# Diagonals of six groups made block by block on VectorE, with both subtractions of those groups on GpSimd

## Chip, core and metric

One NeuronCore of a Trainium2 chip runs the whole kernel. The metric is device microseconds of one execution. TensorE (PE) multiplies matrices, VectorE (DVE) and GpSimd (POOL) work elementwise on SBUF, ScalarE (ACT) does the copies with a scale and the activation functions, and SyncE (SP) issues the DMAs. Each engine runs its own instruction list in order, and they meet at semaphores.

## What is computed

The reference is a gated block with two layers, x being 2 x 256 tokens of 512 columns:

```python
x = x + tanh(g_xattn) * (fake_quant(layernorm(x)) @ fake_quant(ctx))
X   = quant_dequant_fp8(bf16(layernorm(x)))
W0d = quant_dequant_fp8(W0)          # 1792 x 512
W1d = quant_dequant_fp8(W1)          # 512 x 1792
D   = gelu(X @ W0d.T + bias0)        # 512 x 1792, cast to bf16
E   = quant_dequant_fp8(D) @ W1d.T + bias1
x   = x + tanh(g_ffn) * bf16(E)

def quant_dequant_fp8(x):            # per row, per block of 128 columns
    scale = max(amax(abs(block)), 1e-4) / 448
    return fp8_e4m3(block / scale) * scale
```

So every block of 128 x 128 of W0, X, W1 and D is scaled by its rows' maxima, rounded to fp8, scaled back and transposed, since the matrix products need the columns on the partitions.

## The kernel before

`plan` cuts the 166 blocks of 128 x 128 into 25 groups: groups 0 to 4, 7 and 8 are two row tiles of W0 each (8 blocks), 5 and 6 are the 512 tokens of X (8 blocks each), 9 to 16 are W1 in turns of 8 and 6 blocks, and 17 to 24 are D in turns of 8 and 6. A group has two units (of 4 and 4, or 4 and 2 blocks), and a unit fills one PSUM bank when it is transposed.

A group g goes through these steps, each a helper of one engine:

- `amax(g)` on DVE (line 431): the maximum of each row in each block. `floor_amax(g)` (line 440) applies the floor and a shift and writes `amf`, `invert(g)` (line 447) makes the reciprocals.
- `divide(g)` on DVE (line 458): z = x * 448 / amax, in f32, into one of five buffers `ZZ`.
- `large(g)` on ACT (line 657): big = 128 z as fp16.
- `subtract(g)` (line 331 on POOL, line 468 on DVE): tt = z - big, one instruction for each unit of 4 blocks (512 columns) or 2 blocks (256 columns). The sum of tt and big is z rounded to fp8. `SLICES[g]` says how many of the two units POOL takes; DVE takes the rest where g is in `ON_DVE`.
- `diagonals(g)` on POOL (line 321): one `affine_select` spreads the group's scales `amf` to diagonal matrices `diag`, 8 or 6 of them of 128 x 128.
- `turn(g)` on PE (lines 808 and 809): for each block tt times diag plus big times diag. This transposes the block and multiplies it by its scale in one go.
- `move(g)` on ACT (line 675): PSUM to the operand tiles `w0t`, `xt`, `w1t`, `dt_`.

PE's list has, behind `turn(g)`, the products of the first layer that are due (`first`, 16 jobs, lines 822 and 831), whose results go through `gelu` on ACT (line 680) to become D, and from group 18 on `second(g - 1)`, the second layer's products (lines 844 and 848).

The order on each engine is written by hand. In the main loop DVE does, for each g from 6: amax(g+3), invert(g+2), divide(g+1), floor_amax(g+3), and then subtract(g) if g is in `ON_DVE`. POOL does, for each g from 5, diagonals(g) and then its part of subtract(g). ACT does large(g+1), move(g-1), and the gelus of group g-1. Rings bound how far the engines may drift apart: four buffers each for `tt`, `big` and `diag`, five for z, and eight for `amf`.

`ON_DVE` holds 5, 6, 8, 11, 13, 15, 19, 21, 22, 23 and 24. For the last three DVE subtracts both units, for the others only the second; POOL subtracts the first. The groups 8, 11, 13, 15, 19 and 21 are the six that the change touches.

Of the kernel before, what the change touches and what calls it, by code (L numbers as in the profile page):

```python
# [5 lines left out]
ALU = mybir.AluOpType  # L6
# [19 lines left out]
BUFS = 4  # L26
AMS = 8
# [31 lines left out]
def gated_ffn(nc, x, ctx_in, g_xattn, g_ffn, s1, z1, s2, z2, W0, bias0, W1, bias1, out):  # L59
# [11 lines left out]
    groups, units = plan(HC, IC, TT)  # L71
    G = len(groups)
    first_unit = [sum(len(u) for u in units[:g]) for g in range(G + 1)]
    D0 = next(g for g in range(G) if groups[g][0] == "d")
    XG = [g for g in range(G) if groups[g][0] == "x"]
# [10 lines left out]
    jobs_at = {g: [n for n in range(len(JOBS)) if n * len(slots) // len(JOBS) == g - slots[0]] for g in slots}  # L86


    LAST = G - 3
    ON_DVE = XG + [g for g in range(XG[1] + 2, LAST) if groups[g][3] == QW and (g - XG[1]) % 8 != 3] + list(range(LAST, G))  # L90
    SLICES = [(0 if g >= LAST else 1) if g in ON_DVE else 2 for g in range(G)]
    dve_before = [sum(len(units[k]) - SLICES[k] for k in ON_DVE if k < g) for g in range(G)]

# [11 lines left out]
    with ExitStack() as ctx:  # L105
        def sb(name, shape, dt):
            return ctx.enter_context(nc.sbuf_tensor(name, shape, dt))

        def sem(name):
            return ctx.enter_context(nc.semaphore(name))  # L110
# [12 lines left out]
        ident = sb("ident", [P, P], BF16)  # L123
# [28 lines left out]
        amf = sb("amf", [P, AMS, QW], F32)  # L152
# [4 lines left out]
        diag = sb("diag", [P, BUFS, QW, P], BF16)  # L157
# [60 lines left out]
        amax_ready = sem("amax_ready")  # L218
# [5 lines left out]
        t_pool = sem("t_pool")  # L224
        t_dve = sem("t_dve")
        diag_ready = sem("diag_ready")
        tr_done = sem("tr_done")
        op_ready = sem("op_ready")
        f1_done = sem("f1_done")
# [69 lines left out]
        @block.gpsimd  # L299
        def _(pool):  # L300
            pool.memset(ones[:, :], 1.0).then_inc(const_ready, 1)
            pool.memset(scale_row[:, :], FP8_MAX * FP8_MAX).then_inc(const_ready, 1)
            pool.memset(pick[:, 0:SUM_ROW], 0.0)
            pool.memset(pick[:, SUM_ROW:SUM_ROW + 1], 1.0)
            pool.memset(pick[:, SUM_ROW + 1:], 0.0).then_inc(const_ready, 1)
            pool.memset(ident[:, :], 0.0).then_inc(ident_step, 1)
            pool.wait_ge(ident_step, 1)
            pool.affine_select(out=ident[:, :], in_=ident[:, :], compare_op=ALU.not_equal, fill=1.0, base=0,
                               pattern=[[-1, P]], channel_multiplier=1).then_inc(const_ready, 1)
            pool.memset(lh[:, :, :].bitcast(F32), PAIR).then_inc(const_ready, 1)  # L310

            def diagonals(g):

                n = groups[g][3]
                pool.wait_ge(amax_ready, g + 1)
                if g >= BUFS:
                    pool.wait_ge(tr_done, first_unit[g - BUFS + 1])
                src = amf[:, g % AMS, 0:n].unsqueeze(2).broadcast_to((P, n, P))  # L320
                pool.affine_select(out=diag[:, g % BUFS, 0:n, :], in_=src, compare_op=ALU.is_equal, fill=0.0,  # L321
                                   base=0, pattern=[[0, n], [-1, P]], channel_multiplier=1).then_inc(diag_ready, 1)

            def subtract(g):

                if SLICES[g]:
                    pool.wait_ge(big_ready, g + 1)
                c = 0
                for _, _, _, w in units[g][:SLICES[g]]:
                    cols = slice(c * P, (c + w) * P)  # L330
                    pool.tensor_tensor(tt[:, g % BUFS, cols], ZZ[g % len(ZZ)][:, cols], big[:, g % BUFS, cols],  # L331
                                       ALU.subtract).then_inc(t_pool, 1)
                    c += w

            def divide(g):

                n = groups[g][3]
                k = POOL_Z.index(g)
                pool.wait_ge(scale_ready, g + 1)
                pool.tensor_scalar(qp[:, k, 0:n], qp[:, k, 0:n], FP8_MAX, None, ALU.mult).then_inc(qp_step, 1)  # L340
                pool.wait_ge(qp_step, k + 1)
                r = qp[:, k, 0:n].unsqueeze(2).broadcast_to((P, n, P))
                pool.tensor_tensor(ZZ[g % len(ZZ)][:, 0:n * P].rearrange("p (c e) -> p c e", e=P),
                                   source(g).rearrange("p (c e) -> p c e", e=P), r, ALU.mult).then_inc(zp_ready, 1)

            diagonals(0)
            subtract(0)
            diagonals(1)
            divide(1)
            diagonals(2)  # L350
            divide(2)
            diagonals(3)
            subtract(1)
            subtract(2)
            diagonals(4)
            subtract(3)
            subtract(4)
            for g in range(XG[0], G):
                diagonals(g)
                subtract(g)  # L360

        @block.vector
        def _(dve):
# [70 lines left out]
            def floor_amax(g):  # L434

                n = groups[g][3]
                if g >= AMS:
                    dve.wait_ge(diag_ready, g - AMS + 1)
                dve.wait_ge(dve_step, at_amax[g])
                dve.tensor_scalar(amf[:, g % AMS, 0:n], am[:, g % AMS, 0:n], AMAX_FLOOR, F16_SHIFT,  # L440
                                  ALU.max, ALU.mult).then_inc(amax_ready, 1)
# [7 lines left out]
            def divide(g):  # L449

                n = groups[g][3]
                dve.wait_ge(scale_ready, g + 1)
                if YBUFS <= g < len(ZZ):
                    dve.wait_ge(cq_step, 2 * B)
                if g >= len(ZZ):
                    dve.wait_ge(t_pool, sum(SLICES[:g - len(ZZ) + 1]))
                r = qr[:, g % AMS, 0:n].unsqueeze(2).broadcast_to((P, n, P))
                dve.scalar_tensor_tensor(out=ZZ[g % len(ZZ)][:, 0:n * P].rearrange("p (c e) -> p c e", e=P),  # L458
                                         in0=source(g).rearrange("p (c e) -> p c e", e=P), scalar=FP8_MAX, in1=r,
                                         op0=ALU.mult, op1=ALU.mult).then_inc(z_ready, 1)  # L460

            def subtract(g):

                dve.wait_ge(big_ready, g + 1)
                c = sum(w for _, _, _, w in units[g][:SLICES[g]])
                for _, _, _, w in units[g][SLICES[g]:]:
                    cols = slice(c * P, (c + w) * P)
                    dve.tensor_tensor(tt[:, g % BUFS, cols], ZZ[g % len(ZZ)][:, cols], big[:, g % BUFS, cols],  # L468
                                      ALU.subtract).then_inc(t_dve, 1)
                    c += w  # L470
# [18 lines left out]
            dve.wait_ge(x_in[0], 16)  # L489
            spread(0)  # L490
            floor_amax(0)
            spread(1)
            invert(0)
# [98 lines left out]
            for g in range(XG[1], G):  # L592
                if g + 3 < G:
                    amax(g + 3)
                if g + 2 < G:
                    invert(g + 2)
                if g + 1 < G:
                    divide(g + 1)
                if g + 3 < G:
                    floor_amax(g + 3)  # L600
                if g in ON_DVE:
                    subtract(g)
                if g in SECOND_AT:
                    second(SECOND_AT[g])
            for i in range(TT - 1):
# [132 lines left out]
        def _(pe):  # L738
# [50 lines left out]
            def turn(g):  # L789

                q = g % BUFS
                c0 = 0
                pe.wait_ge(diag_ready, g + 1)
                for j, (_, _, _, w) in enumerate(units[g]):
                    u = first_unit[g] + j
                    if j < SLICES[g]:
                        pe.wait_ge(t_pool, sum(SLICES[:g]) + j + 1)
                    else:
                        pe.wait_ge(t_dve, dve_before[g] + j - SLICES[g] + 1)
                    bank, before = bank_of(u)  # L800
                    if before is None:
                        pe.wait_ge(d_ready, len(JOBS))
                    elif before >= 0:
                        pe.wait_ge(op_ready, before + 1)
                    for c in range(w):
                        dst = bank[:, c * P:(c + 1) * P]
                        cols = slice((c0 + c) * P, (c0 + c + 1) * P)
                        pe.matmul(dst, tt[:, q, cols], diag[:, q, c0 + c, :], start=True, stop=False)  # L808
                        last = pe.matmul(dst, big[:, q, cols], diag[:, q, c0 + c, :], start=False, stop=True)  # L809
                    last.then_inc(tr_done, 1)  # L810
                    c0 += w
# [100 lines left out]
```

## Time and profile before

The median of 3 runs is 101.11 us (101.09 to 101.25). The profiled execution took 101.35 us, with a span of 99.6 us between its first and last instruction, so 1.75 us lie outside the span.

| engine | busy us | share of the span | instructions |
|---|---|---|---|
| PE | 81.5 | 82% | 599 |
| DVE | 86.7 | 87% | 182 |
| ACT | 71.5 | 72% | 116 |
| POOL | 71.9 | 72% | 77 |

The time has three parts. Up to about 33 us the inputs come in and the first layer (attention) is done. From there to about 74 us the main loop of groups runs with DVE and POOL, and the last part, to 96 us, is a stretch in which PE has work all the time; the last results leave through ACT, DVE and a DMA. Start times in the timeline rows are in microseconds from the start of the span. The difference between two start times on one engine is what an instruction costs that engine in a row; its duration is some hundredths longer, as one instruction's end overlaps the next one's start. Where an instruction waits for a resource after it has started, its duration contains that wait.

### The profile page before, as it was taken

How to read it: one execution, taken by the hardware profiler on the slowest of the kernel's cores; microseconds unless marked ns; L12 is line 12 of the kernel's file. 1: busy time of each engine (PE TensorE's matmuls, PEld its weight loads, DVE VectorE, ACT ScalarE, POOL GpSimd, SP SyncE). 2: the span in 40 equal slices, each digit the busy share in tenths (PEclk: the TensorE clock that was granted, in tenths of full speed). 3: DMA queues.
4: the chain of work that ended last, by engine and by line, in shares of the span. 5: the costliest groups of instructions: out<-in, count | busy, mean ns of one | idle time of the engine just before them, and what ended most of it. 6: DMA issues, size and time to landing. Idle time of an engine off the chain costs nothing.

```text
span 99.6 us, 1803 instructions
## 1 busy us (share of the span) xinstructions
PE 81.5 (82%) x599; PEld 54.2 (54%) x602; DVE 86.7 (87%) x182; ACT 71.5 (72%) x116; POOL 71.9 (72%) x77
## 2 busy tenths in 40 slices
PE   0009999999999964449989989999989999999950
PEld 0004654344566613347666666666558887878730
DVE  0499999999987999999999999999958999999321
ACT  5006999999996986246999799599889676864320
POOL 6143508999999737629999999999999999910000
PEclk9999999999999999555999999999999999999997
DMA  2999999950000000000000000000000000001703
GB/s 42 330 380 313 358 385 354 407 225 0 7 0 0 0 0 0 7 0 0 0 3 0 3 0 7 0 0 0 0 0 3 7 0 0 0 0 47 266 10 105
DMA packets 5001, 8.12 MB, mean 81 GB/s; under 512 B 382, under 2 KB 2559, under 8 KB 4992
## 3 DMA queue, kind: packets, MB, share of 16 engines
q1 hardware_dynamic: 4992, 8.00, 22.9%
q8 instruction: 5, 0.08, 0.3%
q14 instruction: 4, 0.03, 0.1%
HBM read 6.95 MB, written 1.05 MB: 80 GB/s over the span
## 4 chain that ended last, share of the span: by engine, by line
POOL 32%; PE 23%; DVE 21%; issue 11%; ACT 5%; DMA 4%; SPq 0%; DVEq 0%; POOLq 0%; ACTq 0%
POOL tt L331 21%; POOL diag L321 11%; PE abank L848 7%; PE ebank L848 7%; DVE stats L377 5%; DMA xs<-in_x 4%; DVE xs L386 3%; PE tbank L808 3%; DVE sbank L431 2%; ACT cq L618 2%; PE tbank L809 2%; DVE cs L458 2%; ACT xb L646 2%; DVE zz L458 1%; PE fbank L808 1%
## 5 line engine op out<-in xcount | busy, mean ns | idle before, releaser
L321 POOL TENSOR_SCALAR_AFFINE_SELECT diag<-amf 128x1024 bf16<-128x1024 f32 (+1 forms) x25 | 26.7, 1071 | 7.7 <-DVE amf L440 7.7
L331 POOL TENSOR_TENSOR tt<-zz,big 128x512 f16<-128x512 f32 (+1 forms) x23 | 25.6, 1130 | 6.9 <-ACT big L657 6.8
L808 PE MATMUL tbank<-diag,tt 128*128 128x128 bf16 x166 | 22.9, 228 | 6.9 <-DVE tt L468 3.1
L808 PEld LDWEIGHTS tbank<-diag,tt 128*128 128x128 f16 x166 | 16.6, 102 | 13.4 <-issue 6.3
L657 ACT ACTIVATE big<-zz 128x1024 f16<-128x1024 f32 (+1 forms) x15 | 14.9, 992 | 11.2 <-DVE zz L458 11.1
L809 PE MATMUL tbank<-diag,big 128*128 128x128 bf16 x166 | 22.8, 228 | 0.0
L431 DVE TENSOR_REDUCE sbank<-w0s 128x8 f32<-128x1024 bf16 (+1 forms) x15 | 17.0, 1142 | 5.1 <-DMA w0s<-in_L_ffn_W 3.6
L809 PEld LDWEIGHTS tbank<-diag,big 128*128 128x128 f16 x166 | 17.0, 102 | 0.6 <-issue 0.3
L331 POOL TENSOR_TENSOR tt<-cs,big 128x512 f16<-128x512 f32 (+1 forms) x13 | 14.7, 1153 | 0.0
L657 ACT ACTIVATE big<-cs 128x1024 f16<-128x1024 f32 (+1 forms) x10 | 10.0, 998 | 3.5 <-DVE cs L458 3.5
L831 PE MATMUL fbank<-w0t,xt 128*128 128x512 f32 x32 | 10.4, 460 | 0.0
L431 DVE TENSOR_REDUCE sbank<-w1s 128x8 f32<-128x1024 bf16 (+1 forms) x8 | 8.7, 1081 | 0.0
L458 DVE SCALAR_TENSOR_TENSOR cs<-w0s,sbank 128x1024 f32<-128x1024 bf16 (+1 forms) x7 | 7.9, 1131 | 0.2
L675 ACT ACTIVATE w0t<-tbank 128x512 fp32r<-128x512 f32 x14 | 7.6, 598 | 0.4 <-PE tbank L809 0.4
L675 ACT ACTIVATE w1t<-tbank 128x512 fp32r<-128x512 f32 (+1 forms) x16 | 7.8, 544 | 0.0
L831 PEld LDWEIGHTS fbank<-w0t,xt 128*128 128x128 f32 x32 | 6.4, 219 | 2.4 <-issue 1.1
L831 PE MATMUL abank<-w0t,xt 128*128 128x512 f32 (+1 forms) x32 | 7.7, 363 | 0.0
L848 PE MATMUL ebank<-w1t,dt_ 128*128 128x512 f32 x28 | 7.4, 404 | 0.0
L746 PE MATMUL ebank<-cl,ident 128*128 128x512 bf16 x29 | 7.2, 379 | 0.2
L848 PE MATMUL abank<-w1t,dt_ 128*128 128x512 f32 x28 | 7.2, 402 | 0.0
L468 DVE TENSOR_TENSOR tt<-zz,big 128x512 f16<-128x512 f32 (+1 forms) x7 | 6.8, 977 | 0.0
L458 DVE SCALAR_TENSOR_TENSOR zz<-w0s,sbank 128x1024 f32<-128x1024 bf16 (+1 forms) x6 | 6.7, 1117 | 0.0
(105 smaller groups left out, 150.0 us busy)
## 6 DMA issues: line engine op xcount, KB each, us to landing
cs<-in_ctx SPq DMA_DIRECT2D x4, 512.0 KB, 6.1
w0s<-in_L_ffn_W SPq DMA_DIRECT2D x7, 256.0 KB, 7.7
w1s<-in_L_ffn_W SPq DMA_DIRECT2D x4, 448.0 KB, 9.0
xs<-in_x SPq DMA_DIRECT2D x2, 512.0 KB, 4.5
out<-xs SPq DMA_DIRECT2D x3, 256.0 KB, 2.5
out<-xs SPq DMA_DIRECT2D x2, 128.0 KB, 1.8
b1b<-in_L_ffn_bias SPq DMA_DIRECT2D x1, 128.0 KB, 7.4
prow<-in_L_xattn_x_scale SPq DMA_DIRECT2D x2, 0.0 KB
```

Source lines behind the costliest of these rows:

```text
L321: pool.affine_select(out=diag[:, g % BUFS, 0:n, :], in_=src, compare_op=ALU.is_equal, fill=0.0, base=0, pattern=[[0, n], [-1, P]], channel ...
L331: pool.tensor_tensor(tt[:, g % BUFS, cols], ZZ[g % len(ZZ)][:, cols], big[:, g % BUFS, cols], ALU.subtract).then_inc(t_pool, 1)
L431: at_amax[g] = mark(dve.tensor_reduce(am[:, g % AMS, 0:n], source(g).rearrange("p (c e) -> p c e", e=P), AX.X, ALU.max, apply_absolute_val ...
L458: dve.scalar_tensor_tensor(out=ZZ[g % len(ZZ)][:, 0:n * P].rearrange("p (c e) -> p c e", e=P), in0=source(g).rearrange("p (c e) -> p c e", ...
L468: dve.tensor_tensor(tt[:, g % BUFS, cols], ZZ[g % len(ZZ)][:, cols], big[:, g % BUFS, cols], ALU.subtract).then_inc(t_dve, 1)
L657: act.activation(big[:, g % BUFS, 0:n], ZZ[g % len(ZZ)][:, 0:n], ACT.Copy, scale=BIG).then_inc(big_ready, 1)
L675: act.activation(dst, src, ACT.Copy).then_inc(op_ready, 1)
L746: pe.matmul(bank, ident[:, :], src, start=True, stop=True)
L808: pe.matmul(dst, tt[:, q, cols], diag[:, q, c0 + c, :], start=True, stop=False)
L809: last = pe.matmul(dst, big[:, q, cols], diag[:, q, c0 + c, :], start=False, stop=True)
L831: last = pe.matmul(bank, xt[:, c, i * P:(i + 1) * P], w0t[:, c, c0 * P:(c0 + w) * P], start=False, stop=(c == HC - 1))
L848: last = pe.matmul(bank, dt_[:, i % 2, c, :], w1t[:, c, :], start=(c == 0 and i < TT - 1), stop=(c == IC - 1))
```

## The change

For the six groups of `DVE_DIAG` (8, 11, 13, 15, 19, 21), POOL no longer makes the diagonals, and DVE no longer subtracts the second unit. POOL subtracts both units instead, and DVE makes the eight diagonal matrices in eight `tensor_scalar` instructions of 128 x 128, each the bf16 identity times one column of `amf`, at the place in its list where the subtraction was. PE's `turn` waits on a semaphore of its own for these groups, and `floor_amax` waits for POOL's diagonals only where POOL makes them. Groups 5, 6 and 22 to 24 stay as they were.

```diff
@@ plan of the engines
+    DVE_DIAG = [g for g in ON_DVE if XG[1] < g < LAST]
+    ON_DVE = [g for g in ON_DVE if g not in DVE_DIAG]
+    POOL_DIAG = [g for g in range(G) if g not in DVE_DIAG]
     SLICES = [(0 if g >= LAST else 1) if g in ON_DVE else 2 for g in range(G)]
@@ gpsimd
             for g in range(XG[0], G):
-                diagonals(g)
+                if g in POOL_DIAG:
+                    diagonals(g)
                 subtract(g)
@@ vector, floor_amax
-                if g >= AMS:
-                    dve.wait_ge(diag_ready, g - AMS + 1)
+                if g >= AMS and g - AMS in POOL_DIAG:
+                    dve.wait_ge(diag_ready, POOL_DIAG.index(g - AMS) + 1)
@@ vector
+            def diagonals(g):
+                n = groups[g][3]
+                dve.wait_ge(amax_ready, g + 1)
+                if g >= BUFS:
+                    dve.wait_ge(tr_done, first_unit[g - BUFS + 1])
+                for c in range(n):
+                    ins = dve.tensor_scalar(diag[:, g % BUFS, c, :], ident[:, :], amf[:, g % AMS, c:c + 1], None, ALU.mult)
+                ins.then_inc(diag_dve, 1)
@@ vector, main loop
                 if g in ON_DVE:
                     subtract(g)
+                if g in DVE_DIAG:
+                    diagonals(g)
@@ tensor, turn
-                pe.wait_ge(diag_ready, g + 1)
+                if g in DVE_DIAG:
+                    pe.wait_ge(diag_dve, DVE_DIAG.index(g) + 1)
+                else:
+                    pe.wait_ge(diag_ready, POOL_DIAG.index(g) + 1)
```

## Rows read from the trace of the kernel before

**Rows 1.** The page's fourth part: shares of the chain that ended last.

```profile
POOL 32%; PE 23%; DVE 21%; issue 11%; ACT 5%; DMA 4%; SPq 0%; DVEq 0%; POOLq 0%; ACTq 0%
```

**Rows 2.** Busy time by stretch: length, then PE, PEld, DVE, ACT, POOL, granted clock, DMA.

```profile
55.00:65.00 10.00, 9.42 (x82) 6.64 (x81) 10.00 (x19) 8.29 (x17) 10.00 (x10) 1.00 0.01 2
...
74.60:96.10 21.50, 21.38 (x174) 16.81 (x174) 18.02 (x29) 13.25 (x25) 12.85 (x12) 1.00 0.10 38
```

**Rows 3.** Timeline of DVE around subtract(13): start us, us, instruction.

```profile
58.76 0.14 DVE L440 TENSOR_SCALAR amf<-sbank 128x8 f32<-128x8 f32 x1
...
59.80 0.93 DVE L458 SCALAR_TENSOR_TENSOR cs<-w1s,sbank 128x768 f32<-128x768 bf16 x1
60.65 0.14 DVE L440 TENSOR_SCALAR amf<-sbank 128x6 f32<-128x6 f32 x1
60.72 0.94 DVE L468 TENSOR_TENSOR tt<-cs,big 128x512 f16<-128x512 f32 x1
61.58 1.22 DVE L431 TENSOR_REDUCE sbank<-w0s 128x8 f32<-128x1024 bf16 x1
```

**Rows 4.** Timeline of POOL: subtract(7), and diagonals(13) to diagonals(15).

```profile
44.09 2.29 POOL L331 TENSOR_TENSOR tt<-zz,big 128x512 f16<-128x512 f32 x2 [2.65 <-ACT big L657]
...
60.03 1.09 POOL L321 TENSOR_SCALAR_AFFINE_SELECT diag<-amf 128x1024 bf16<-128x1024 f32 x1
61.09 1.60 POOL L331 TENSOR_TENSOR tt<-cs,big 128x512 f16<-128x512 f32 x1
62.64 0.87 POOL L321 TENSOR_SCALAR_AFFINE_SELECT diag<-amf 128x768 bf16<-128x768 f32 x1
63.47 1.80 POOL L331 TENSOR_TENSOR tt<-cs,big 128x512 f16<-128x512 f32 x2
65.22 1.09 POOL L321 TENSOR_SCALAR_AFFINE_SELECT diag<-amf 128x1024 bf16<-128x1024 f32 x1
```

**Rows 5.** Timeline of ACT: large(13).

```profile
58.87 1.06 ACT L657 ACTIVATE big<-cs 128x1024 f16<-128x1024 f32 x1
```

**Rows 6.** Timeline of DVE: subtract(22), two subtractions in a row.

```profile
84.83 0.67 DVE L468 TENSOR_TENSOR tt<-zz,big 128x512 f16<-128x512 f32 x1
...
85.43 1.30 DVE L468 TENSOR_TENSOR tt<-zz,big 128x256 f16<-128x256 f32 x1
```

**Rows 7.** Timeline of POOL over the same time: diagonals(23), diagonals(24).

```profile
84.88 2.58 POOL L321 TENSOR_SCALAR_AFFINE_SELECT diag<-amf 128x1024 bf16<-128x1024 f32 x2
...
86.41 1.04 POOL L321 TENSOR_SCALAR_AFFINE_SELECT diag<-amf 128x768 bf16<-128x768 f32 x1
```

**Rows 8.** Groups of DVE by shape (busy us, mean ns): a 256-column subtraction alone.

```profile
L468 DVE TENSOR_TENSOR tt<-cs,big 128x256 f16<-128x256 f32 x1 | 0.4, 414 | 0.0
```

**Rows 9.** Timeline of DVE: `tensor_scalar` with a scalar read from SBUF.

```profile
11.89 0.22 DVE L525 TENSOR_SCALAR qx_scale<-rstd,rs 128x4 f32<-128x4 f32 x1
12.02 0.21 DVE L526 TENSOR_SCALAR corner<-ident,nf 128x1 f32<-128x1 bf16 x1
...
15.18 0.54 DVE L390 TENSOR_SCALAR lh<-xs,qx_scale,qx_bias 128x512 uint8<-128x512 f32 x1
15.63 0.20 DVE L447 RECIPROCAL qp<-amf 128x8 f32<-128x8 f32 x1
```

**Rows 10.** Timeline of POOL: diagonals(1), beside DVE's 15.18.

```profile
15.33 1.33 POOL L321 TENSOR_SCALAR_AFFINE_SELECT diag<-amf 128x1024 bf16<-128x1024 f32 x1 [4.01 <-DVE amf L440]
```

**Rows 11.** Timeline of DVE: subtract(8), subtract(11), amax(22) and subtract(21).

```profile
48.09 1.02 DVE L468 TENSOR_TENSOR tt<-cs,big 128x512 f16<-128x512 f32 x1
...
55.23 1.25 DVE L468 TENSOR_TENSOR tt<-zz,big 128x512 f16<-128x512 f32 x1
...
75.08 0.96 DVE L431 TENSOR_REDUCE sbank<-w0s 128x6 f32<-128x768 bf16 x1 [1.50 <-ACT w0s L680]
...
82.13 0.95 DVE L468 TENSOR_TENSOR tt<-zz,big 128x512 f16<-128x512 f32 x1
```

**Rows 12.** Timeline of PE: turn(22), first matmul of its second unit.

```profile
87.02 0.22 PE L808 MATMUL fbank<-diag,tt 128*128 128x128 bf16 x1
```

More of the change, by code:

```diff
@@ L226, in gated_ffn @@
         diag_ready = sem("diag_ready")
+        diag_dve = sem("diag_dve")
         tr_done = sem("tr_done")
```

## The prediction, made before the changed kernel ran

> **What bounds the kernel now.** I read the chain that ended last first: POOL holds 32% of it, PE 23%, DVE 21% [rows 1]. Then the busy time by stretch. From 55 to 65 us DVE and POOL are both busy for the full 10.00 us, and from 74.6 to 96.1 us PE is, for 21.38 of 21.50 [rows 2]. So the time is the main loop's length, set by DVE and POOL, plus a tail in which PE has no gap. A delay of DVE in the main loop comes out at the end nearly in full, unless it meets one of the two engines' own gaps.
>
> Then I read both engines' timelines side by side, because two engines that are both "full" may be waiting inside their instructions. They do. DVE's subtraction of group 13 costs 0.86 us (60.72 to 61.58) [rows 3], while the same instruction costs 0.60 (84.83 to 85.43) where it starts unhindered [rows 6]. POOL's subtraction started at 61.09 took 1.60 us, against 1.14 each in the pair at 44.09 [rows 4]. POOL's 61.09 is about where DVE's work begins after a wait for POOL's diagonals, which ended there. The two engines take turns on something that both need.
>
> **What the six groups lose and gain.** For each group POOL loses one diagonal instruction, 1.06 us (60.03 to 61.09), and gains a subtraction, 1.14 [rows 4], a wash of +0.08, and it no longer loses some 0.46 (1.60 less 1.14) to DVE's subtraction. DVE loses a slot of 0.86 [rows 3], 0.94 for group 8 (its 1.02 less the 0.08 by which duration and slot differ), 1.18 for group 11 (1.25 less 0.07) [rows 11], and gains eight `tensor_scalar` of 128 columns. The new waits on `amax_ready` and on `tr_done` (transposes four groups back) are met long before. Group g's diagonals now come behind divide(g+1) in DVE's list, so what stands behind them is amax(g+4), invert(g+3), divide(g+2), and with that ACT's large(g+2) and POOL's next subtraction; PE's turn(g) waits for the last of the eight.
>
> **The price of one small instruction.** No row has a bf16 `tensor_scalar` of 128 columns. Its fixed part: one of 128x4 with one scalar from SBUF has a slot of 0.13 (11.89 to 12.02) [rows 9]; one that takes only constants has 0.07 (60.65 to 60.72) [rows 3]. Its rate: the quantisation of 512 columns, two scalars from SBUF, has a slot of 0.45 (15.18 to 15.63) [rows 9]. Were both its scalars to cost 0.06 each above 0.07, the 512 columns would take 0.26, near 0.5 ns a column, whereas the subtraction of two tensors has 0.60 for 512 [rows 6], near 1 ns. With 16-bit operands I expect 0.25 ns a column, 0.03 in all: 0.13 + 0.03 = 0.16 us, eight make 1.28. The bounds are 0.10 (0.07 + 0.03) and 0.26 (0.13 + 0.13 at 1 ns a column), so 0.8 to 2.1 us for a group.
>
> The Trainium skill (VectorE: DVE Perf Modes, The TRN2 errata) gives an SBUF operation a cost of 58 cycles plus the columns over the mode's factor, at 0.96 GHz. By that the estimate for one instruction is 0.09 us, eight would cost 0.75, and the DVE's slot would get shorter. The row at 12.02 speaks against it for scalars that come from SBUF [rows 9].
>
> **Who else needs the port.** This decides the sum. At 15.33 POOL's diagonals took 1.33 us [rows 10] instead of 1.09 [rows 4], and they began while DVE's quantisation ran, from 15.18 to 15.63 [rows 9]: the 0.24 extra is about what was left of it. So a `tensor_scalar` from SBUF to SBUF shuts POOL out, and the pair of subtract(22) shows what happens when DVE issues two such instructions in a row. The first ran unhindered from 84.83; POOL's diagonals(23) were issued at 84.88 and ended at 86.41 [rows 7], 1.53 instead of 1.06. DVE's second one, 256 columns wide, was issued at 85.43 and took 1.30 [rows 6], against 0.41 alone [rows 8]. The engine that waited got the port when the other's instruction ended, although DVE had its next one ready, and kept it for its whole instruction. DVE gets in between POOL's instructions in the same way (60.72). They alternate one to one.
>
> The Trainium skill (SBUF — State Buffer, Who interferes with whom) says that the two engines share a port pair, which the one that issues first holds for its whole instruction while the other "fully blocks". The trace agrees.
>
> With eight instructions instead of one in such a slot, DVE waits out one POOL instruction ahead of each of the eight, as long as POOL has work that is ready. In group 13: DVE would start its diagonals at 60.72. The tile big(13) is ready at 59.93 (58.87 + 1.06) [rows 5], POOL has no diagonals to make first, and its first subtraction runs to about 61.05. From there POOL has, ready: its second subtraction 1.14, diagonals(14) 0.83 (62.64 to 63.47), and subtract(14) 1.75 (63.47 to 65.22) [rows 4]. Then it starves, since divide(15) stands behind DVE's diagonals. The five POOL instructions let five of DVE's through: 0.33 + 1.14 + 0.83 + 1.75 = 4.05 us, and the last three run in a row, 3 x 0.16 = 0.48. The slot becomes 4.5 us.
>
> **The sum.**
> - Group 8: group 9 has eight blocks, and POOL has diagonals(10) ready too. When DVE starts at 48.09, POOL (done with group 7 at 46.4 [rows 4]) should be in its second subtraction, with about 0.9 left: 0.9 + 1.06 + 2.28 + 0.83 = 5.1, and three in a row, 5.5. Less 0.94: +4.6.
> - Groups 11 and 13: 4.5 less 1.18 is +3.3, 4.5 less 0.86 is +3.6.
> - Group 15: diagonals(17) is POOL's and ready too, 1.06 more and one small instruction fewer in a row: 5.4 less 0.86, +4.5. So far +16.0.
> - DVE's wait for a gelu ahead of amax(22), 1.50 [rows 11], is covered, since PE and ACT get more room: -1.5.
> - Group 19: 4.5 less 0.85, +3.65. DVE comes to group 21 at 82.13 [rows 11] + 16.0 - 1.5 + 3.65 = 100.3.
> - Group 21: POOL's list has two subtractions and then the diagonals of 22, 23 and 24. 4.6 us: DVE is done at 104.9.
> - To the last transposes of group 22, DVE has `second`, invert, divide(23) and two subtractions, in all some 0.6 + 0.1 + 1.1 + 0.60 + 0.35 = 2.8 by their slots: 107.7. PE began them at 87.02 [rows 12], so the shift is +20.7. PE's work behind that is the same.
>
> The profiled execution took 101.35 us: 101.35 + 20.7 = 122.0. Its median stands 0.24 lower, which changes nothing here. The forecast is **122 us**. If each gap between POOL's instructions lets two of DVE's through, a slot is some 0.8 us shorter, 117. If POOL loses 0.1 us at each turn, or PE's clock falls in the gaps (PE idles some 4 us in each of the six slots), it is 125 to 127.
>
> **The rivals.**
> - *DVE keeps the port between its small instructions.* Nothing in the trace has two as short as these in a row with POOL waiting, so it can't be excluded; against it stands the pair of subtract(22). Then the slot is 0.3 of waiting and 1.28: 1.6 us, +0.7 in each group, 2.6 up to group 15 (group 11 gains less), of which the gelu wait covers a part of 0.7 to 1.5; with +0.7 from group 19 and some 0.7 from group 21 less the margin that DVE has there (0.3 to 1), the end is about 2 later: 103.3.
> - *The small instructions run at 1 ns a column and never need the port.* The quantisation's rate and the 0.24 of [rows 10] speak against it. The slot is 2.1, +1.2 in each of six groups, less the 1.5 and 0.9 of margins: about +4.6, 106.
> - *Faster.* The small instructions cost 0.10 each and hardly wait: the slot is 0.8, no longer than before, and POOL no longer loses 0.46 in each group. POOL's list is then ahead where it lags today: it reaches group 17's subtraction about 1 us late behind diagonals(17). From 0.86 us for eight the sign turns; below, up to 1 us is won at the start of PE's tail: 100.5.
>
> The Trainium skill's 58 cycles (VectorE: DVE Perf Modes, The TRN2 errata) would put the small instructions at the last case's price, but its rule of the port adds the waits back.
>
> **Chances.** The alternation has 0.70, nearly all of it between 115 and 127; the kept port 0.14; no port 0.09; faster 0.05 and no change 0.02. The range of 103 to 127 takes in the first three but for their edges. Faster by over 0.2% 0.05, within 0.2% 0.02, slower 0.93 (0.2% is about what a measurement of this kernel can tell from no change).
>
> **What the next profile would show.** Right: eight DVE instructions for each group, of which five last 0.7 to 1.3 us and the last three 0.2; POOL idle 2 to 3 us in each pair of groups, waiting for ACT; PE waiting for DVE's diagonals; DVE's busy share still near full. Wrong: durations of 0.2 throughout (the kept port or the low price), or 0.3 with POOL's durations untouched (no port).

## The result, and the profile after

The changed kernel takes 126.31 us (median of 4 runs, 125.16 to 128.55) against 101.16 in the same session. Runs over 1.5% above the fastest of their kernel, here the one of 128.55 us, count as slow and are left out of every ratio below, though not of the medians. By the others the changed kernel takes 1.245 times as long, with a 95% interval of 1.233 to 1.257. The prediction was 122.0, within 103 to 127. The profiled execution took 125.58 us with a span of 123.8, so it is 24.2 us behind the profiled one of before.

From the page of the changed kernel, the busy time of each engine, some of the slices, the chain (to be compared with [rows 1]), and the costliest VectorE group:

```profile
PE 92.2 (74%) x602; PEld 60.8 (49%) x602; DVE 108.2 (87%) x224; ACT 72.3 (58%) x116; POOL 69.3 (56%) x77
...
DVE  0799999998899999999999999999549999999402
...
POOL 6136099999857379915956906924579329300000
PEclk9999999999997555955999998555599999769999
...
DVE 51%; PE 19%; issue 19%; ACT 5%; DMA 3%; DVEq 0%; SPq 0%; ACTq 0%
...
L475 DVE TENSOR_SCALAR diag<-ident,amf 128x128 bf16<-128x128 bf16 x48 | 28.4, 661 | 0.0
```

GpSimd has left the chain and VectorE holds half of it. GpSimd's row of slices has holes where it was full before, and TensorE's clock falls four times (the fives in `PEclk`) where it fell once before. The 48 small instructions have a mean of 661 ns. Their single rows show where that comes from. The timeline of VectorE in group 13, one row from each of several narrow windows, "x7" being the seven instructions from that start on:

```profile
67.14 0.14 DVE L447 TENSOR_SCALAR amf<-sbank 128x6 f32<-128x6 f32 x1
67.20 4.66 DVE L475 TENSOR_SCALAR diag<-ident,amf 128x128 bf16<-128x128 bf16 x8
...
67.61 4.26 DVE L475 TENSOR_SCALAR diag<-ident,amf 128x128 bf16<-128x128 bf16 x7
...
68.73 3.14 DVE L475 TENSOR_SCALAR diag<-ident,amf 128x128 bf16<-128x128 bf16 x6
...
69.54 2.33 DVE L475 TENSOR_SCALAR diag<-ident,amf 128x128 bf16<-128x128 bf16 x5
...
70.68 1.19 DVE L475 TENSOR_SCALAR diag<-ident,amf 128x128 bf16<-128x128 bf16 x4
...
71.30 0.57 DVE L475 TENSOR_SCALAR diag<-ident,amf 128x128 bf16<-128x128 bf16 x3
...
71.46 0.41 DVE L475 TENSOR_SCALAR diag<-ident,amf 128x128 bf16<-128x128 bf16 x2
```

GpSimd over the same time:

```profile
66.48 2.27 POOL L337 TENSOR_TENSOR tt<-cs,big 128x512 f16<-128x512 f32 x2 [1.17 <-ACT big L675]
68.70 0.87 POOL L327 TENSOR_SCALAR_AFFINE_SELECT diag<-amf 128x768 bf16<-128x768 f32 x1
69.53 1.80 POOL L337 TENSOR_TENSOR tt<-cs,big 128x512 f16<-128x512 f32 x2
```

The slots of VectorE's eight are 0.41, 1.12, 0.81, 1.14, 0.62, and then 0.16 three times. Those are what was left of a subtraction, a second one, the diagonals of group 14, a third subtraction, and one of 256 columns. GpSimd's instructions keep the durations of [rows 4], as they lose next to nothing at a turn. From 71.3 us on GpSimd has nothing ready, and starves until

```profile
75.38 2.27 POOL L337 TENSOR_TENSOR tt<-zz,big 128x512 f16<-128x512 f32 x2 [4.05 <-ACT big L675]
```

The slots of the six groups, each from the start of its first small instruction to the next instruction of VectorE, beside the terms of the prediction:

| group | predicted us | measured us |
|---|---|---|
| 8 | 5.5 | 5.60 |
| 11 | 4.5 | 3.16 |
| 13 | 4.5 | 4.59 |
| 15 | 5.4 | 5.46 |
| 19 | 4.5 | 4.39 |
| 21 | 4.6 | 4.70 |

### The profile page after: what moved, and what is told of

It reads as the page before. It is cut to its first block, busy times and chain, and to the rows that moved or that the text cites. A ratio compares the mean times of both kernels' runs of the same rounds, so it can differ in the third digit from the quotient of the medians.

```text
span 123.8 us, 1844 instructions
## 1 busy us (share of the span) xinstructions
PE 92.2 (74%) x602; PEld 60.8 (49%) x602; DVE 108.2 (87%) x224; ACT 72.3 (58%) x116; POOL 69.3 (56%) x77
## 4 chain that ended last, share of the span: by engine, by line
DVE 51%; PE 19%; issue 19%; ACT 5%; DMA 3%; DVEq 0%; SPq 0%; ACTq 0%
DVE diag L475 20%; DVE sbank L438 8%; PE abank L869 5%; DVE stats L384 4%; DVE zz L465 4%; PE fbank L852 3%; DMA xs<-in_x 3%; PE ebank L869 3%; PE tbank L829 2%; DVE xs L393 2%; DVE amf L447 2%; PE tbank L830 2%; ACT cq L636 2%; DVE sbank L454 2%; DVE cs L465 2%
## 5 line engine op out<-in xcount | busy, mean ns | idle before, releaser
L337 POOL TENSOR_TENSOR tt<-zz,big 128x512 f16<-128x512 f32 (+1 forms) x26 | 27.7, 1085 | 24.4 <-ACT big L675 24.3
L829 PE MATMUL tbank<-diag,tt 128*128 128x128 bf16 x166 | 26.8, 251 | 19.2 <-DVE diag L475 11.5
L829 PEld LDWEIGHTS tbank<-diag,tt 128*128 128x128 f16 x166 | 18.5, 114 | 27.3 <-DVE diag L475 13.9
L475 DVE TENSOR_SCALAR diag<-ident,amf 128x128 bf16<-128x128 bf16 x48 | 28.4, 661 | 0.0
L830 PE MATMUL tbank<-diag,big 128*128 128x128 bf16 x166 | 26.9, 251 | 0.0
L327 POOL TENSOR_SCALAR_AFFINE_SELECT diag<-amf 128x1024 bf16<-128x1024 f32 (+1 forms) x19 | 19.1, 1011 | 7.6 <-DVE amf L447 7.6
L337 POOL TENSOR_TENSOR tt<-cs,big 128x512 f16<-128x512 f32 (+1 forms) x16 | 17.2, 1099 | 3.9 <-ACT big L675 3.9
L830 PEld LDWEIGHTS tbank<-diag,big 128*128 128x128 f16 x166 | 19.0, 114 | 0.6 <-issue 0.3
L852 PE MATMUL fbank<-w0t,xt 128*128 128x512 f32 x32 | 12.7, 539 | 0.0
L698 ACT ACTIVATE w0s<-fbank 128x512 bf16<-128x512 f32 x8 | 4.8, 597 | 4.8 <-PE fbank L852 4.6
```

The source lines that it names most:

```text
L475: ins = dve.tensor_scalar(diag[:, g % BUFS, c, :], ident[:, :], amf[:, g % AMS, c:c + 1], None, ALU.mult)
L852: last = pe.matmul(bank, xt[:, c, i * P:(i + 1) * P], w0t[:, c, c0 * P:(c0 + w) * P], start=False, stop=(c == HC - 1))
```

## The experiments

The theory is that one GpSimd instruction passes for each small VectorE instruction as long as GpSimd has work ready, through a port that both need. The rivals are the amount of VectorE work, GpSimd's second subtraction, and another cause of the waits. All ratios below are to the kernel before, run in the same session.

**The same instructions from PSUM.** The identity is copied to PSUM once.

```diff
+        idp = sbank[:, 256:384]
...
+            mark(dve.tensor_copy(idp, ident[:, :]))
...
-                    ins = dve.tensor_scalar(diag[:, g % BUFS, c, :], ident[:, :], amf[:, g % AMS, c:c + 1], None, ALU.mult)
+                    ins = dve.tensor_scalar(diag[:, g % BUFS, c, :], idp, amf[:, g % AMS, c:c + 1], None, ALU.mult)
```

> The changed kernel, but the eight small instructions read the identity from a copy in PSUM (one more DVE copy of 128 columns early, about 0.2 us) and write the same diagonals to SBUF. Alternation at a shared SBUF port: an instruction with one source in PSUM doesn't need it, so no instruction waits for GpSimd; each runs at 1 ns a column, slot 0.26 to 0.30 us, eight 2.1 to 2.4 instead of 3.2 to 5.6. Time 105 to 108 us although every unhindered instruction is dearer than the 0.16 us of the changed kernel. Rival (the waits come from something else that VectorE and GpSimd share, such as the writes to the diagonal tiles or semaphores): durations of about 1.1 us stay and the time stays at 124 to 128.

106.86 us, ratio 1.053 (1.049 to 1.058). All 48 instructions last the same, in VectorE's groups by shape:

```profile
L476 DVE TENSOR_SCALAR diag<-sbank,amf 128x128 bf16<-128x128 f32 x48 | 12.9, 340 | 0.0
```

and the timeline of group 8 shows eight in 2.06 us, 0.26 each, while GpSimd was busy:

```profile
47.97 2.15 DVE L476 TENSOR_SCALAR diag<-sbank,amf 128x128 bf16<-128x128 f32 x8
50.03 0.95 DVE L439 TENSOR_REDUCE sbank<-w1s 128x6 f32<-128x768 bf16 x1
```

A dearer instruction saves 19 us, only because its source lies in PSUM (as f32, and so at the lower rate). So the waits come with the source, a bf16 tile in SBUF, and the mode it allows; destination, scalars, order and semaphores are the same. Place and type of the source changed together, so the run does not tell them apart. The Trainium skill (SBUF — State Buffer, Who interferes with whom) says that a VectorE instruction with at most one SBUF input and outside its two-port modes does not contend with GpSimd. The run agrees: 0.340 us mean in all 48.

**One instruction a group.**

```diff
-                for c in range(n):
-                    ins = dve.tensor_scalar(diag[:, g % BUFS, c, :], ident[:, :], amf[:, g % AMS, c:c + 1], None, ALU.mult)
-                ins.then_inc(diag_dve, 1)
+                src = amf[:, g % AMS, 0:n].unsqueeze(2).broadcast_to((P, n, P))
+                eye = ident[:, :].unsqueeze(1).broadcast_to((P, n, P))
+                dve.tensor_tensor(diag[:, g % BUFS, 0:n, :], eye, src, ALU.mult).then_inc(diag_dve, 1)
```

> The changed kernel, but VectorE makes the eight diagonals of a group in one instruction of 1024 columns, identity times scales, both read from SBUF. Alternation: one turn at the port instead of eight, so 0.3 to 0.5 us of waiting and about 1.13 of its own, slot 1.5 instead of 3.2 to 5.6; time 103 to 105 us. Rival (the cost is the work of making diagonals on VectorE, or that GpSimd has both subtractions): the slot stays over 3 us and the time over 115.

105.08 us, ratio 1.037 (1.035 to 1.040), at the upper edge of what was expected. The slot of group 8 is 2.05 us, that of group 13 1.47, and the six together are 9.8. GpSimd pays too, once a group: its diagonals of 8 blocks behind the start of VectorE's instruction take 2.08 instead of 1.09. From the timelines of VectorE and then GpSimd:

```profile
48.03 2.12 DVE L476 TENSOR_TENSOR diag<-ident,amf 128x1024 bf16<-128x1024 bf16 x1
50.08 0.95 DVE L438 TENSOR_REDUCE sbank<-w1s 128x6 f32<-128x768 bf16 x1
```
```profile
49.02 2.08 POOL L327 TENSOR_SCALAR_AFFINE_SELECT diag<-amf 128x1024 bf16<-128x1024 f32 x1
```

In eight instructions the same columns cost 27.9 us over the six groups: the number of turns decides, and not the work.

**No diagonals in the six groups.** The call is left out, with TensorE's wait for it; the transposes of those groups use what their buffers hold.

```diff
-                if g in DVE_DIAG:
-                    diagonals(g)
```

> The changed kernel without the diagonals of the six groups at all (left out; the transposes of those groups use what the buffers hold, so the output is not the reference's). GpSimd still has both subtractions. If all the loss lies in the small instructions' slots, the time is 99 to 101.5 us: VectorE is freed of 0.86 in six groups, GpSimd's work is as before. Rival (moving the second subtraction to GpSimd costs by itself, since the transposes wait longer for it): above 103 us.

101.99 us, ratio 1.006 (1.002 to 1.009). With GpSimd's second subtraction in place and some 0.9 us of VectorE's list gone six times, the kernel is 0.6% slower than before. So that subtraction is not where the 25 us come from, and nothing is won by freeing VectorE. VectorE only reaches its wait for a gelu sooner:

```profile
74.86 0.96 DVE L438 TENSOR_REDUCE sbank<-w0s 128x6 f32<-128x768 bf16 x1 [5.20 <-ACT w0s L696]
```

That wait ends at 74.86 where it ended at 75.08 before [rows 11]. The prediction's faster rival thus had no room, since even diagonals that cost nothing did not make this kernel faster.

**GpSimd's subtractions in one instruction, in pieces of two blocks, and in single blocks.**

In one, from group 7 on:

```diff
+                if g > XG[1] and SLICES[g] == 2:
+                    cols = slice(0, groups[g][3] * P)
+                    pool.tensor_tensor(tt[:, g % BUFS, cols], ZZ[g % len(ZZ)][:, cols], big[:, g % BUFS, cols],
+                                       ALU.subtract).then_inc(t_pool, 2)
+                    return
```

> The changed kernel, but from group 7 on GpSimd subtracts both units of a group in one instruction (an estimated 2.1 us for 1024 columns, 1.6 for 768). GpSimd has three instructions ready beside a group's diagonals instead of five. If each turn at the port costs one whole GpSimd instruction as long as there is work, three of eight wait, some 1.3 + 0.83 + 1.6 = 3.8 us, and five run in a row, 0.8: slot 4.4 to 4.8, as before, the time 123 to 127 (the transposes start later, VectorE is as before). Rival (what counts is the number of VectorE's instructions that wait): three waits instead of five, slot under 3.5 and time under 120.

125.96 us, ratio 1.238. In group 13 three small instructions wait and five run in a row, and the slot is 4.69 us. The timeline, as above:

```profile
68.31 4.78 DVE L480 TENSOR_SCALAR diag<-ident,amf 128x128 bf16<-128x128 bf16 x8
...
69.75 3.33 DVE L480 TENSOR_SCALAR diag<-ident,amf 128x128 bf16<-128x128 bf16 x7
...
70.56 2.52 DVE L480 TENSOR_SCALAR diag<-ident,amf 128x128 bf16<-128x128 bf16 x6
...
72.19 0.89 DVE L480 TENSOR_SCALAR diag<-ident,amf 128x128 bf16<-128x128 bf16 x5
```

Two blocks an instruction:

```diff
-                    cols = slice(c * P, (c + w) * P)
+                    for b in range(c, c + w, 2):
+                        cols = slice(b * P, (b + 2) * P)
```

> The changed kernel, but GpSimd subtracts two blocks (256 columns) an instruction, 0.63 us each. In the run with one block an instruction two of VectorE's 48 small instructions waited 6 and 8 us while GpSimd's short ones went through one behind the other, some 15 of them, and the other groups alternated one to one. If the alternation holds at 0.63 us, eight waits are 7 x 0.63 + 0.83, less what remains of the first: slots of 4.4 to 5.3 us, no small instruction above 1.2 us, time 123 to 127. If a short GpSimd instruction can follow the one before it ahead of a waiting VectorE, some wait lasts longer than one GpSimd instruction, over 1.5 us.

125.93 us, ratio 1.241. No small instruction is above 1.13 us, and the slots are 4.94, 3.28, 4.27, 5.57, 4.50 and about 4.8. So longer or shorter pieces make little difference: what counts is the GpSimd work that is ready, as long as its pieces are not more than the eight turns.

One block an instruction:

```diff
-                    cols = slice(c * P, (c + w) * P)
+                    for b in range(c, c + w):
+                        cols = slice(b * P, (b + 1) * P)
```

> The changed kernel, but GpSimd subtracts block by block (128 columns an instruction, an estimated 0.38 us from 1.14 for 512 and 0.63 for 256), 166 less the last groups' instructions instead of 42. GpSimd's whole work rises by some 1.5 us in a pair of groups. If each small VectorE instruction waits out one GpSimd instruction, whatever its length, eight of them now take some 8 x 0.4 + 0.45 = 3.6 us where they took 4.4 to 5.6: time 119 to 123 us. If instead the slot lasts as long as GpSimd has work that is ready, it grows with GpSimd's work, to 5.5 to 6.5 us, and the time is 128 to 133.

125.01 us, ratio 1.234 (1.230 to 1.237), above the 119 to 123 of one reading and below the 128 to 133 of the other. (The 166 of the expectation, and of the section on the kernel before, are the transposes into `tbank`; with 18 into `fbank` there are 184 blocks.) Four groups do what the alternation says, with slots of 3.66, 3.25, 2.84 and 3.25. In two the first small instruction waits for nearly all that GpSimd has. The one of group 11:

```profile
59.79 5.96 DVE L477 TENSOR_SCALAR diag<-ident,amf 128x128 bf16<-128x128 bf16 x1
```

and GpSimd meanwhile:

```profile
57.08 5.49 POOL L338 TENSOR_TENSOR tt<-zz,big 128x128 f16<-128x128 f32 x14
62.48 0.90 POOL L327 TENSOR_SCALAR_AFFINE_SELECT diag<-amf 128x768 bf16<-128x768 f32 x1
63.31 2.38 POOL L338 TENSOR_TENSOR tt<-zz,big 128x128 f16<-128x128 f32 x6
```

It ends with the last of them, at 65.7. In group 19 the first waits 7.96 us. The port is not always handed over in the order of asking. The six slots add up to 29.0 us, against 27.9 in the changed kernel; the kernel is yet no slower, as VectorE's wait for the gelu ahead of amax(22) is 0.46 us here and 2.96 there.

**The same with VectorE's small instructions apart.**

```diff
                 for c in range(n):
+                    if c:
+                        dve.wait_ge(dve_step, steps[0])
```

> The kernel in which GpSimd subtracts block by block, with each of VectorE's small instructions waiting on a semaphore for the one before it to end, about 0.1 us more between them. There one small instruction of group 11 waited 5.96 us and one of group 19 near 8, while GpSimd's short instructions passed it. If such a wait depends on the small instructions being issued back to back, it is gone: none longer than 1.2 us, slots of 3.5 to 4.5. If it depends on how GpSimd's short instructions follow one another, one or two waits over 3 us are there again, in whatever group.

One execution, 126.58 us. The long waits are there again, in the same two groups, 5.94 and 6.46 us:

```profile
59.75 5.94 DVE L479 TENSOR_SCALAR diag<-ident,amf 128x128 bf16<-128x128 bf16 x1
...
92.66 6.46 DVE L479 TENSOR_SCALAR diag<-ident,amf 128x128 bf16<-128x128 bf16 x1
```

In both kernels it is the first of its eight that waits so long, and here each of the others is issued only when the one before it has ended. So it isn't the small instructions being issued back to back. It was seen only behind GpSimd instructions of 0.39 us; which moment of asking makes it is open.

**Group 13 alone.** `DVE_DIAG = [13]`.

> The kernel before with the change made for group 13 alone. Eight small instructions, five of which wait out one GpSimd instruction each: slot 4.4 to 4.7 us where the subtraction had 0.86, so VectorE is 3.7 later behind it. The wait ahead of amax(22), 1.50 before, takes up at most that much, and if TensorE's work up to it comes as late as VectorE's, nothing: 101.3 + 2.2 to 3.7 = 103.5 to 105 us. Rival (the loss needs all six groups, each making the next one's wait): slot under 2.5 us and time under 102.5.

The ratio is 1.034 (1.030 to 1.038). It rests on two runs, of 105.16 and 105.25 us, just above the range; the median of all four is 106.26. The slot is 5.51 us, not 4.4 to 4.7, because the diagonals of group 15 are GpSimd's again in this kernel and were ready too. They are the sixth GpSimd instruction in the way:

```profile
60.87 5.59 DVE L475 TENSOR_SCALAR diag<-ident,amf 128x128 bf16<-128x128 bf16 x8
```
```profile
64.99 1.09 POOL L327 TENSOR_SCALAR_AFFINE_SELECT diag<-amf 128x1024 bf16<-128x1024 f32 x1
```

One slot longer by 5.51 - 0.86 = 4.65 makes the kernel 3.4% longer, about 3.5 us, so one group alone costs, without the other five. In the profiled execution, the one of 107.26 us, nothing of the 4.65 was taken up: the wait for the gelu ahead of amax(22) was 2.16 us, longer than the 1.50 before. Where the runs of 105.2 took up some 1.2 us of it, no trace shows.

**TensorE kept busy in the gaps.**

```diff
             for g in range(2, G):
+                fill({8: 12, 14: 5, 15: 9}.get(g, 0), ebank[:, :], cl[:, 0, 0, :])
                 turn(g)
```

> The changed kernel with idle-time matmuls of 512 columns on TensorE whose result nobody reads: 12 ahead of the transposes of group 8, 5 ahead of group 14's and 9 ahead of group 15's, where TensorE waited 3.2, 1.5 and 2.1 us. In the changed kernel the granted clock was at the lower level from 76 to 90 us, the transposes of group 15 began at 81.7 and VectorE waited 2.96 us for a gelu ahead of amax(22), where the prediction had this wait gone. If the wait is there because TensorE went through groups 15 and 16 at 1.2 GHz, it shrinks to under 0.7 us, the small instructions' slots stay as they are, and the time falls by 2 to 3.5 us, to 122 to 124 (beside about 126). Rival (the gelu waits for the late diagonals of group 15 alone, at whatever clock): the wait stays at 2.5 to 3 and the time at 125 to 127.

124.28 us, ratio 1.221 (1.214 to 1.228), 2.0 below the changed kernel's median and just above what was expected. Busy time and clock from 76 to 90 us, first of the changed kernel and then of this one:

```profile
76.00:90.00 14.00, 11.89 (x56) 7.50 (x55) 12.37 (x22) 6.78 (x13) 8.36 (x9) 0.51 0.00 1
```
```profile
76.00:90.00 14.00, 11.31 (x79) 6.53 (x78) 13.80 (x24) 8.83 (x17) 9.30 (x10) 1.00 0.00 1
```

The wait ahead of amax(22), before and behind the edit:

```profile
91.32 0.96 DVE L438 TENSOR_REDUCE sbank<-w0s 128x6 f32<-128x768 bf16 x1 [2.96 <-ACT w0s L698]
```
```profile
90.26 0.96 DVE L438 TENSOR_REDUCE sbank<-w0s 128x6 f32<-128x768 bf16 x1 [0.46 <-ACT w0s L698]
```

The wait fell by 2.5 us. Counted from the end of group 15's diagonals (81.56 in the changed kernel, 82.99 here), amax(22) began 9.76 and 7.27 us later, which is 2.5 us again. So these 2.5 us were TensorE's lower clock and not the late diagonals. The expectation that the slots stay missed in one: group 11's grew from 3.16 to 4.54 us, to what had been predicted. In the changed kernel TensorE's granted clock from 52 to 60 us was 0.57, and here 1.00. With TensorE slow, gelus had held ScalarE, and big(12) came too late for GpSimd to be in VectorE's way. For this reason amax(22) began only 1.1 us earlier. The rest of the profile's gain of 2.0 us came behind group 21, where the clock did not fall this time, from 104 to 112 us, although TensorE had waited 2.36 us for group 21's diagonals and had no such matmuls there. The run does not show that the edit did this.

**The same in the kernel before.** 17 such matmuls in the waits of groups 5 and 6.

```diff
+    FILL_UNIT = {(5, 0): 4, (5, 1): 3, (6, 0): 2, (6, 1): 8}
...
+                    fill(FILL_UNIT.get((g, j), 0), ebank[:, :], cl[:, 0, 0, :])
```

> The kernel before with 17 idle-time matmuls of 512 columns on TensorE in the waits of the groups 5 and 6 (4 and 3 ahead of group 5's units, 2 and 8 ahead of group 6's), where TensorE waited up to 2.1 us and the granted clock averaged 0.57 from 40 to 48 us. The next jobs of the first layer (8 matmuls, 3.27 us from 44.44) then run at the upper level, about 0.9 us sooner. If that feeds the wait for a gelu ahead of amax(22) (1.50 us), the time falls by 0.3 to 1 us, to 100.3 to 101. If VectorE and GpSimd set the pace up to group 17 whatever TensorE does, it stays within 0.3 us of before.

101.23 us, ratio 1.000 (0.998 to 1.003). The clock is full all through, from 40 to 48 us in place of 0.57:

```profile
40.00:48.00 8.00, 5.72 (x43) 3.37 (x41) 7.89 (x14) 3.58 (x6) 5.35 (x6) 1.00 0.01 2
```

The wait ahead of amax(22) is 1.50 as before, so the faster clock bought nothing here: the second outcome expected. No version that was run beats the kernel before.

## Why the prediction came out as it did

- **The price of a small instruction**, 0.16 us: measured to the hundredth (71.30 to 71.46). The Trainium skill's 58 cycles and a quarter cycle a column (VectorE: DVE Perf Modes, The TRN2 errata) give 0.09 as an estimate; the trace does not agree, with 0.16 for one whose scalar lies in SBUF. From PSUM it was 0.26, the prediction's upper bound.
- **The alternation**, read from a single pair of rows [rows 6, 7]: right, in all six groups, and by far the largest term. Five of the six slots are within 0.11 us of the prediction's.
- **Group 11's slot**, 4.5 predicted, 3.16 measured. The step took for granted that subtract(12) was ready; at TensorE's lower clock it wasn't, and at the full clock the slot was 4.54 (TensorE kept busy). This made the kernel 1.3 us faster than the sum.
- **"DVE's wait for a gelu is covered, since PE and ACT get more room: -1.5"**: this step failed. The wait grew from 1.50 to 2.96 us, so the term is +1.5, 3.0 us off. More room was the wrong thing to ask about. The transposes of group 15 stood behind the late diagonals, as TensorE's timeline shows:

```profile
81.69 0.29 PE L829 MATMUL tbank<-diag,tt 128*128 128x128 bf16 x1 [2.11 <-DVE diag L475]
```

  TensorE's clock had fallen at about 76.3 us, behind idle times of 1.13 and 1.50 us, and from 76 to 90 us it was 0.51, the lower of its two levels (1.2 GHz). The experiment with TensorE kept busy puts 2.5 of the 3.0 us down to this clock.
- **Up to the diagonals of group 19** the two errors leave the start at 93.23 us: +16.2 against subtract(19)'s 76.99, where the sum had +14.5.
- **The tail**: "PE's work behind that is the same" failed too, by 1.6 us. The sum let the last transposes of group 22 wait for VectorE's subtraction, but VectorE ended that at 109.38, and TensorE came to group 22 only at 110.71. It had waited for group 21's diagonals, and from their transposes to those of group 22 it needed 3.94 us, where the kernel before needed 2.34. In the run with TensorE kept busy, where the clock stayed full at this place, it was 2.46. TensorE's timelines, first of before and then of the changed kernel, the first transposes of groups 21 and 22:

```profile
84.22 0.22 PE L808 MATMUL tbank<-diag,tt 128*128 128x128 bf16 x1
...
86.56 0.23 PE L808 MATMUL fbank<-diag,tt 128*128 128x128 bf16 x1
```
```profile
106.77 0.23 PE L829 MATMUL tbank<-diag,tt 128*128 128x128 bf16 x1 [2.91 <-DVE diag L475]
...
110.71 0.23 PE L829 MATMUL fbank<-diag,tt 128*128 128x128 bf16 x1
```

  The work was the same and the clock was not, as the busy time by stretch shows:

```profile
104.00:106.00 2.00, 0.00 (x0) 0.00 (x0) 2.00 (x3) 0.00 (x0) 2.00 (x3) 1.00 0.00 0
106.00:108.00 2.00, 1.23 (x14) 1.24 (x15) 2.00 (x7) 0.00 (x0) 0.18 (x1) 0.76 0.00 0
108.00:110.00 2.00, 2.00 (x9) 1.66 (x7) 2.00 (x4) 1.44 (x2) 0.00 (x0) 0.50 0.00 0
110.00:112.00 2.00, 2.00 (x18) 1.54 (x17) 2.00 (x4) 1.95 (x5) 0.00 (x0) 0.89 0.00 0
```

  From group 22 on the shift stays at 24.1 us, up to ScalarE's last results (120.25).
- **The sum again**: against the profiled 125.58 us the forecast is 3.5 short: 1.7 up to group 19, 1.6 in the tail, and some 0.2 of small differences.
- **What the profile would show**: the durations held, but the first of the eight lasted 0.29 to 0.50 us in five of the groups and not 0.7, and GpSimd's longest idle stretches were 3.3 to 4.1 us and not 2 to 3.
- **The variants of 117 and 125 to 127**: two small instructions in one gap were not seen; GpSimd losing 0.1 us at each turn neither, its pairs last 2.27 as ever. The falling clock was named there as a cost but left out of the sum, and it is most of what the sum lacked.
- **Luck**: the shorter slot of group 11 was not foreseen, and it offset part of the miss. With that slot as predicted and all else as it was, an estimate from these rows is 126.31 + 1.3 = 127.6 us, above the range.
- **The rivals**: the port kept by VectorE (103.3) did not happen. No port (106) was made by the first experiment and gave 106.86. The faster one had no room, as the run without diagonals shows.

## What to carry to other kernels

Beside a busy GpSimd, count VectorE's instructions that read SBUF through the shared port, and not only their time: each can wait out a whole instruction of the other, and eight cheap ones cost 3 to 6 us where one of the same work costs 1.4 to 2.1. If small ones are needed, a source in PSUM avoids the port even at a lower rate. And where a change makes TensorE idle, ask what the time would be with what comes behind the gap at the lower clock, and say which of the two the forecast takes. It is not certain to come: in the changed kernel the granted clock stayed at 1.00 from 96 to 100 us behind a wait of 2.12 us for group 19's diagonals, and fell at 107 behind one of 2.91.

## What was not expected of the hardware

- A waiting VectorE instruction can be passed over: with GpSimd's instructions at 0.39 us each, one of VectorE's waited 5.96 us and another 7.96, while in four other groups of the same execution they alternated one to one. Where all of GpSimd's instructions took 0.63 us and more, no small instruction waited longer than one of them.
- GpSimd hardly pays for the turns it gives: beside eight small instructions its pair of subtractions took 2.27 us, as alone (2.29 in [rows 4]).
